# Low halves of the probabilities on GpSimd alone, row scores ahead of a layer's steps, and more held banks, in a four-layer graph network

### What does this kernel compute?

```python
h = relu(layernorm(x))            # layer 0: one head, scores of width 64
e = (h @ Ws) @ (h @ Wt).T
x = x + softmax(where(adj > 0, e, NEG_BIG)) @ (h @ Wc)

h = relu(layernorm(x))            # layer 1: four heads of width 32
Q, K, V = (heads(h @ W.T) for W in (Wq, Wk, Wv))
s = where(adj != 0, Q @ K.T / sqrt(32), -inf)
x = x + concat(softmax(s) @ V) @ Wo.T + bo

h = relu(layernorm(x))            # layers 2 and 3: additive scores
x = x + gat(h, adj, ...)          # leaky_relu(s1[:, None] + s2[None, :]), softmax, @ values
```

### What was edited?

- DVE_LOW0 and DVE_COLS1 go: in layer 0 VectorE took five low parts of eight, in layer 1 columns 0 to 319 of each. Now GpSimd takes all of them (512 columns in layer 0, 1024 in layer 1), except the last two of layer 1 (before: the last three), which are VectorE's.
- Ahead of layer 1's steps the order is new: all four scores of the second unit on the first half of the keys come ahead of the steps, V of the first half goes behind two scores, and the useless products are placed otherwise. The low part of the second half's queries (QL, 1, 0, 1) goes behind step 1, and what waited for it at step 1 waits elsewhere.
- S1_LEAD starts the count of scores owed at 2, so that scores beside the steps run further ahead.
- Two projections of layer 0 get banks 5 and 6 for themselves, and QK(1, 0, 1) bank 7 in place of 5. The first value products of each of the two layers wait until such a bank has been read.

```diff
--- before.py
+++ after.py
@@ -50,11 +50,10 @@
 VW = D + 1
 LAG = 3
 S1_RATE = 2.0
+S1_LEAD = 2.0
 WARM_UP = 56
 PLACES = 6
-DVE_LOW0 = (0, 2, 3, 5, 6)
-DVE_COLS1 = 320
-ALL_DVE1 = 29
+ALL_DVE1 = 30
 DVE_MASK = (7,)
 S1_ROW0, S1_ROW1 = DK, 3 * DH
 
@@ -113,15 +112,15 @@
             put(("OUT", 0, (s - LAG) // T))
 
 
-    put(("LN", 1, 1), ("V", 1, 0), *s1(1, 0, 2, 0), *s1(1, 0, 3, 0), ("WARM", 8, 3), ("VL", 1, 0), *s1(1, 1, 0, 0))
-    put(("WARM", 6, 3), ("NR", 1, 1), ("T", 1, 1), ("WARM", 4, 3), *s1(1, 1, 1, 0), ("QK", 1, 1, 1), ("SHIFT",), ("V", 1, 1))
+    put(("LN", 1, 1), *s1(1, 0, 2, 0), *s1(1, 0, 3, 0), ("V", 1, 0), *s1(1, 1, 0, 0), ("WARM", 10, 3), ("VL", 1, 0))
+    put(("NR", 1, 1), ("T", 1, 1), *s1(1, 1, 1, 0), *s1(1, 1, 2, 0), ("WARM", 2, 3), ("QK", 1, 1, 1), *s1(1, 1, 3, 0))
+    put(("SHIFT",), ("V", 1, 1))
     for t in range(HT):
         put(*s1(1, 0, t, 1))
-    put(("QK", 1, 0, 1), *s1(1, 1, 2, 0), ("WARM", 6, 3), ("MX", 1, 0), ("QL", 1, 1, 1), ("M", 1, 0))
-    put(("VL", 1, 1), ("QL", 1, 0, 1))
-
-
-    waiting = s1(1, 1, 3, 0) + [x for t in range(HT) for x in s1(1, 1, t, 1)] + [("MX", 1, 1)]
+    put(("QK", 1, 0, 1), ("WARM", 8, 3), ("MX", 1, 0), ("QL", 1, 1, 1), ("M", 1, 0), ("VL", 1, 1), ("WARM", 4, 5))
+
+
+    waiting = [x for t in range(HT) for x in s1(1, 1, t, 1)] + [("MX", 1, 1)]
     for u in range(2, 2 * HEADS):
         scores = [x for t in range(HT) for x in s1(1, u, t, 0, 1)]
         waiting += scores[0:1] + [("M", 1, u - 1)] + scores[1:] + [("MX", 1, u)]
@@ -129,9 +128,10 @@
     steps = HT * 2 * HEADS
     half = steps // 2
     beside = {s: [] for s in range(steps + LAG)}
+    beside[1] += [("QL", 1, 0, 1)]
     for later, *items in L2_BEFORE:
         beside[half + later] += items
-    owed = 0.0
+    owed = S1_LEAD
     for s in range(steps + LAG):
         if s < steps:
             put(("S2", 1, s), ("EXP", 1, s))
@@ -203,7 +203,8 @@
     return [x for x in SCHEDULE if x[0] == item[0]].index(item) + 1
 
 
-HELD_BANK = {("QK", 0, 1, 0): 3, ("QK", 0, 1, 1): 4, ("QK", 1, 1, 1): 4, ("V", 1, 1): 6, ("QK", 1, 0, 1): 5}
+HELD_BANK = {("QK", 0, 1, 0): 3, ("QK", 0, 1, 1): 4, ("V", 0, 0): 5, ("QK", 0, 0, 1): 6,
+             ("QK", 1, 1, 1): 4, ("V", 1, 1): 6, ("QK", 1, 0, 1): 7}
 ROTATED = [item for item in WORK if item not in HELD_BANK]
 
 
@@ -213,11 +214,9 @@
 
 def low_cols(layer, s, vector):
 
-    if layer == 0:
-        return slice(0, HALF) if (s % 8 in DVE_LOW0) == vector else None
-    if s >= ALL_DVE1:
-        return slice(0, 2 * HALF) if vector else None
-    return slice(0, DVE_COLS1) if vector else slice(DVE_COLS1, 2 * HALF)
+    if vector != (layer == 1 and s >= ALL_DVE1):
+        return None
+    return slice(0, HALF) if layer == 0 else slice(0, 2 * HALF)
 
 
 LOWS = [item for item in SCHEDULE if item[0] == "LO"]
@@ -586,7 +585,6 @@
                         pe.wait_ge(qk_ready, nth("QL", 1, 1, 1))
                     if s == 1:
                         pe.wait_ge(v_lo, nth("VL", 1, 1))
-                        pe.wait_ge(qk_ready, nth("QL", 1, 0, 1))
                     pe.wait_ge(st_in[0][h][hf], 3 * 16)
                     pe.wait_ge(st_in[1][h][j // 2], 3 * 16)
                     for i in range(2):
@@ -599,6 +597,8 @@
             def weigh_values0(s):
                 hf, kt = divmod(s, T)
                 pe.wait_ge(v_lo, nth("VL", 0, kt // HT))
+                if s == 0:
+                    pe.wait_ge(qk_ready, nth("QL", 0, 0, 1))
                 pe.wait_ge(exp_done, nth("EXP", 0, s))
                 wait_low(pe, 0, s)
                 at = place(0, s, PLACES)
@@ -622,6 +622,8 @@
                 pe.wait_ge(v_lo, nth("VL", 1, j // 2))
                 pe.wait_ge(exp_done, nth("EXP", 1, s))
                 wait_low(pe, 1, s)
+                if s == 0:
+                    pe.wait_ge(qk_ready, nth("QL", 1, 0, 1))
                 if j == 0 and u > 0:
                     pe.wait_ge(acc1_out, u)
                 at, width = place(1, s, PLACES), 2 * DH + 1
```

### Where does the old version spend its time?

How to read it: one execution, slowest core, us unless ns; L and a number is a source line. 1 busy time by engine, 2 the same in 40 slices (tenths; PEclk the granted TensorE clock), 3 DMA queues, 4 the chain that set the end, 5 groups by cost and what they waited for, 6 DMA issues and landing times.

```text
span 271.0 us, 4838 instructions; the slowest of 8 cores (266.9 to 271.0 us)
## 1 busy us (share of the span) xinstructions
PE 207.3 (77%) x1635; PEld 134.7 (50%) x1635; DVE 214.0 (79%) x567; ACT 109.3 (40%) x173; POOL 140.5 (52%) x144
## 2 busy tenths in 40 slices
PE   6875998997896989888985987843197776269693
PEld 6541666763322345544643744520086675039682
DVE  3887874866787667999999577688899959989972
ACT  1453663420362324555552262304154643234461
POOL 5730132624262354767864455487586826539580
PEclk9997999999995556999998589996569889555999
DMA  5993000011112000000000000000000000000011
GB/s 135 291 324 88 0 2 2 0 30 47 43 51 52 19 2 0 2 0 4 0 2 0 2 0 2 0 1 0 0 2 0 1 0 1 2 0 0 0 41 39
DMA packets 8471, 8.05 MB, mean 30 GB/s; under 512 B 2048, under 2 KB 7424, under 8 KB 8448
## 3 DMA queue, kind: packets, MB, share of 16 engines
q1 hardware_dynamic: 8448, 7.75, 10.0%
HBM read 5.65 MB, written 0.52 MB: 23 GB/s over the span
## 4 chain that ended last, share of the span: by engine, by line
PE 41%; DVE 25%; issue 14%; POOL 12%; ACT 5%; POOLq 1%; DVEq 0%
POOL adj_sb L1356 10%; DVE junk L1072 7%; PE bank L594 4%; PE bank L595 4%; PE bank L553 4%; DVE p_lo L1088 4%; PE bank L514 3%; PE bank L721 3%; PE bank L732 2%; PE bank L524 2%; PE bank L727 2%; PE bank L632 2%; DVE hn L941 2%; PE bank L577 1%; PE bank L561 1%
## 5 line engine op out<-in xcount | busy, mean ns | idle before, releaser
L1308 POOL TENSOR_TENSOR p_lo<-p 128x704 f16<-128x704 f32 (+1 forms) x35 | 48.2, 1393 | 44.6 <-ACT p L819 44.4
L1072 DVE CUSTOM_DVE_ANT_0 junk<-bank,mask_a 128x512 bf16<-128x512 f32 x80 | 52.4, 683 | 16.6 <-PE bank L553 13.0
L819 ACT ACTIVATE p<-bank 128x1024 f32<-128x1024 f32 (+1 forms) x48 | 42.4, 883 | 50.4 <-PE bank L595 36.2
L721 PE MATMUL bank<-v,adj_sb 128*128 128x129 f32 x256 | 39.8, 319 | 9.9 <-ACT adj_sb L844 9.9
L1356 POOL TENSOR_TENSOR adj_sb<-adj_sb,mask_t 128x512 f32<-128x512 f32 x28 | 36.5, 1334 | 15.7 <-DVE adj_sb L1182 15.7
L721 PEld LDWEIGHTS bank<-v,adj_sb 128*128 128x128 f32 x256 | 37.1, 229 | 13.2 <-ACT adj_sb L844 6.1
L1088 DVE TENSOR_TENSOR p_lo<-p 128x320 f16<-128x320 f32 (+2 forms) x42 | 34.5, 827 | 2.9 <-ACT p L819 2.9
L844 ACT ACTIVATE adj_sb<-adj_sb,s_slope 128x512 f32<-128x512 f32 x32 | 22.9, 721 | 26.6 <-POOL adj_sb L1356 26.6
L594 PE MATMUL bank<-mask_t,ident_b 128*128 128x512 bf16 x64 | 27.9, 437 | 5.8 <-issue 5.1
L1143 DVE CUSTOM_DVE_ANT_0 junk_g<-s_all,mask_a 128x512 bf16<-128x512 f16 x32 | 28.9, 938 | 1.4 <-ACT s_all L860 1.4
L595 PE MATMUL bank<-st_q,st_k 97*128 97x512 f16 x64 | 28.3, 443 | 0.0
(11 more groups left out here) (159 smaller groups left out, 400.2 us busy)
## 6 DMA issues: line engine op xcount, KB each, us to landing
adj_sb<-in_adj SPq DMA_DIRECT2D x8, 512.0 KB, 11.7
x_sb<-in_x SPq DMA_DIRECT2D x2, 256.0 KB, 4.1
st_k<-high SPq DMA_DIRECT2D x16, 32.0 KB, 1.9
st_q<-high SPq DMA_DIRECT2D x16, 32.0 KB, 1.9
out<-x_sb SPq DMA_DIRECT2D x2, 256.0 KB, 3.1
w_v<-in_v SPq DMA_DIRECT2D x4, 64.0 KB, 6.5
st_k<-low SPq DMA_DIRECT2D x8, 32.0 KB, 1.9
st_q<-low SPq DMA_DIRECT2D x8, 32.0 KB, 1.9
```

The costliest lines, as they stand in the source:

```text
L721: last = pe.matmul(bank[:, bk, col:col + VW], p_gat[:, s % 4, tile_cols(n)], values[:, kt], start=first, stop=(kt == T - 1), skip_group_ch ...
L819: act.activation(p32[:, at, 0:width], flat, ACT.Exp, scale=scale).then_inc(exp_done, 1)
L1072: dve.tensor_tensor_reduce(junk[:, nth("S1", layer, u, t, kh) % WK], bk, mask_a[:, hf * HT + t, cols_of(kh)], 1.0, -3.0e38, ALU.add, ALU.m ...
L1308: pool.tensor_tensor(p_lo[:, at, cols], p32[:, at, cols], p_hi[:, at, cols], ALU.subtract)\
```

### How long did it take before?

| | before |
|---|---|
| time, median of 3 runs | 272.75 us (271.01 to 272.81) |
| profiled execution, its own time | 272.8 us |
| its span, slowest core (core 3) | 271.0 us (cores 266.9 to 271.0) |
| busy: TensorE / VectorE / ScalarE / GpSimd | 207.3 / 214.0 / 109.3 / 140.5 us |
| mean granted TensorE clock, core 3 | 0.853 |
| layer 0's last value products start | 58.5 us |
| layer 1's first step starts on TensorE (S2, step 0) | 74.7 us |
| layer 1's last value product starts | 165.4 us |

### What did the forecast say?

Layer 1's steps were taken as bound early by TensorE at a falling clock, later by VectorE, then GpSimd after the change. Gains 0.5 + 2 + 4 + 1.5 = 8 us gave about 265 us, range 259 to 271.

### Did it help?

The kernel now needs 2.7% more time.

The changed kernel takes 279.34 us (median of 4 runs, 278.53 to 279.89); the kernel before took 271.9 us beside it. It is slower, 1.027 times the time of before, interval 1.022 to 1.033. The profiled execution took 279.9 us; its slowest core has a span of 278.1 us, the others lie between 272.2 and 278.0. Executions in the slower of two states (longer, at a lower granted clock) are left out of all times and ratios: two of four (278.9 and 280.3 us) of the kernel with the low parts divided as before, one of four of the kernel with the two instructions in other forms.

What follows compares the result with a forecast made beforehand.

Steps and rivals of the forecast that it cites:

- the gain at the changes of units: Layer 1: the maxima row goes out two steps earlier, ending seven waits of 1.3 us (9 us); 4 us taken, GpSimd filling part.
- seven bubbles of 1.3 us: Layer 1, changes of units: TensorE mostly waits 1.3 us from maxima row to the step needing it; seven make 9 us.
- The terms for the move to GpSimd: Low parts moved off VectorE: half a microsecond at most gained in layer 0, 2 us in layer 1.
- Layer 0: Layer 0, TensorE busiest: moving ten low parts off VectorE gains half a microsecond at most.
- Ahead of layer 1's steps: From 58.5 to 74.7 us: scores fill the wait for normalised rows, one low part leaves the path; gain 1.5 us.
- GpSimd's 1024 columns: Layer 1: a GpSimd low part of 1024 columns estimated at 2.0 to 2.1 us, from 1.4 us for 704.
- the limit: Layer 1, later steps: GpSimd becomes the limit at about 2.4 us for each step, hardly below today's pace.
- The danger that the prediction named: Layer 1: full GpSimd delays products and layer 2's normalising; 2.9 us each step, 277 us; slower by over 1%: chance 0.09.
- The other half of it: Layer 1, part of the way to a slower kernel: GpSimd so full that products wait for every low part.

### Why was the prediction wrong?

The forecast was a gain of 8 us, to 265 us; the kernel took 279.3 us, 2.7% more than before.

**The main cause.** In the change TensorE stands 17.7 us of layer 1 at seven maxima rows, where it waits for VectorE (before: 0.6 us, and 1.8 us for the scores). At five of them, 11.9 us, it waits for the two VectorE instructions on 4 columns that make the row; at the last one, 5.3 us, for the normalising for layer 2, which stands right ahead of these two in VectorE's list. Two things make the wait together. GpSimd's low parts hold such VectorE instructions up, one GpSimd instruction for each. And the lead in the scores moves the two a step earlier in the list, out of a halt in which GpSimd waits for the unit's denominators, into the middle of four low parts (this is read from the timelines; no run moves the maxima alone). At these five rows a pair took 0.3 to 0.8 us before and takes 3.0 to 3.6 us now, while TensorE's work between the last scores and the row is nearly the same. The wider low parts make each hold longer, up to 1.9 us with 1024 columns against 1.4 with 704. With the low parts divided as before and the rest of the change kept, the wait was still 13.1 us and the kernel took 273.7 and 277.7 us, no gain.

Two repairs turn the loss into a gain of a little over 1%, with GpSimd at all the low parts. With the row sent one step later and nothing else, the wait at the rows was 0.4 us and the time 268.4 us, though 7.0 us of waiting for VectorE came up at the scores. With the order kept and the two instructions in forms that GpSimd does not hold up, the wait was 7.1 us and the time 268.3 us.

**The step that failed** is the gain at the changes of units. The prediction said that the row would go out two steps earlier and that seven bubbles of 1.3 us behind it would go, 4 us net. The schedule's count was right, and the bubbles did go: TensorE's idle time there was 5.8 us before, up to 0.9 us at a row (the 1.3 us count the row's own products), and nothing after. But the making of the row was put at nothing. It moved along with the row, into GpSimd's busy stretch, and a wait of 2.1 to 2.8 us ahead of the row came up at five rows, one of 5.3 us at the last.

**The terms for the move to GpSimd failed too**, half a microsecond in layer 0 and 2 us in layer 1. With the low parts alone moved in the kernel before, the time rose from 271.9 to 275.4 us. The prediction had read a VectorE low part that took 1.50 us beside a running GpSimd instruction, and booked its removal as a gain. It did not ask which other VectorE instructions are held in the same way. The maxima and the normalising are, and the hold grew with GpSimd's instructions: VectorE lost all its low parts but two, and its busy time in layer 1's steps only fell from 74.5 to 69.3 us (slowest cores).

The Trainium skill, page "SBUF — State Buffer", section "Who interferes with whom", says that a VectorE instruction with two SBUF inputs, or one in a two-port mode such as tensor_scalar can enter, contends with a GpSimd instruction that reads SBUF, that whichever comes first holds the other up for its whole instruction, and that tensor_reduce on trn2 never contends. These traces agree: 1.77 and 1.88 us at most for the first two beside GpSimd, 0.164 us at most for the reduction.

**Layer 0** was forecast at a gain of half a microsecond and came out at nothing. Its steps begin 2.0 us earlier (25.1 to 23.1 us): at 23.1 to 23.6 us in the four kernels with the two projections in banks of their own, the only part of the change that reaches that stretch, and at 25.1 and 25.4 us in the two without. The steps then took 2.4 us longer. With the low parts divided as before, and the rest of the change kept, they took 33.4 us in place of 35.4. So the move to GpSimd takes the gain back: 1.4 us of it are a wait of TensorE for a low part that GpSimd starts late, behind its own share of the normalising for layer 1.

**Ahead of layer 1's steps** 1.5 us were forecast; the stretch took 17.3 us in place of 16.5. The cores tell two stories apart. In the four kernels with the new order, the cores that kept a granted clock of 1.00 from 60 to 66 us took 16.2 or 16.3 us, a gain of 0.2 to 0.3 us. All others had 0.53 to 0.88 there and took 17.6 to 19.2 us; in the kernel before all eight had 1.00. The fall comes right behind a wait of TensorE for VectorE (2.06 us in the change), among the useless products: on one core of the change ten of them took 4.45 us, on another nine took 2.11 us. Why some cores lose the clock there and others do not is open.

**What was right.** GpSimd's 1024 columns were put at 2.0 to 2.1 us, and took 1.94 us on average (1.86 in a full queue). GpSimd is not the limit: with the same low parts layer 1's steps ran at 84.8 us once the row went out later, 2.65 us each. The danger that the prediction named, a longer halt at layer 2's normalising, is real: 6.6 us for four instructions, one wait of 5.3 us for TensorE. The other half of it, products waiting for low parts, was 5.5 us in layer 1 and 1.4 in layer 0.

With the row one step later, the change is worth 3.5 us and not the 8 that were forecast.

### What carries over to other kernels?

Before work goes to GpSimd, list every VectorE instruction on the critical chain that reads two SBUF tensors or is a tensor_scalar in SBUF, however small: beside a busy GpSimd each cost up to one whole GpSimd instruction, so a chain of two on 4 columns cost 3.0 to 3.6 us here. When an engine with an in-order list gets an item earlier, look at what produces it, and at what runs beside the producer at its new place: here the producer left a halt of GpSimd and came into its busy stretch. A form with one input (a reduction) or another engine took 0.16 to 0.2 us in its place.

### What did the runs show of the hardware that was not expected?

The held instruction's own length made no difference: 128x4 elements, which take 0.16 us alone, took 1.76 us, and each of four normalising instructions of 0.28 us took up to 1.93 us, one for each GpSimd instruction, while GpSimd kept its pace (7.45 us for four). VectorE's maxima of the scores, with one input in PSUM and one in SBUF, are not held: 0.686 us in the median of 80 and 0.693 us at most, 0.68 and 0.69 us at 130.56 and 132.51 us beside the GpSimd instructions of the timeline above (median before: 0.685).

Two cores of the changed kernel stood the same 2.46 us at the same row; then core 0 ran its 512-column products in 0.63 us and core 3 in 0.38 us (timelines of core 0, then core 3):

```profile
89.84 0.58 PE L560 MATMUL bank<-ident_h,mneg 128*1 128x128 f16 x4 [2.46 <-DVE mneg L1084]
...
90.76 0.63 PE L593 MATMUL bank<-st_q,st_k 97*128 97x512 f16 x1
```

```profile
88.69 0.38 PE L560 MATMUL bank<-ident_h,mneg 128*1 128x128 f16 x4 [2.46 <-DVE mneg L1084]
...
89.24 0.38 PE L593 MATMUL bank<-st_q,st_k 97*128 97x512 f16 x1
```

The granted clock was 0.57 on core 0 from 89.8 to 97.0 us, and 1.00 on core 3 from 88.7 to 96.0 us. Core 0's span was 278.1 us and core 3's 272.4. So the same stand can be followed by either clock. Over layer 1's steps core 0 had 0.83 and took 97.8 us, core 3 had 0.90 and took 92.8 us: the clock behind the waits separates the cores by some 5 us, but the cores with the better clock lose against before as well. With the row a step later the mean granted clock was 0.89 to 0.91 on all cores, in the change 0.87 to 0.89, before 0.85 to 0.89.
